# An mLSTM block on one core: the look-ahead normalise and transposes of x in an earlier place

**Profile.** The page is one execution under the profiler, slowest core; times in us unless marked ns, Lnnn a source line. Parts: engine busy times, 40 slices in busy tenths (PEclk is TensorE's granted clock), DMA queues, the critical chain, the costliest instruction groups (busy, mean ns, idle before and its releaser), DMA issues. The chain is left out here.

```text
span 2140.3 us, 37023 instructions
## 1 busy us (share of the span) xinstructions
PE 2069.8 (97%) x12096; PEld 1748.6 (82%) x12096; DVE 1611.2 (75%) x3159; ACT 1211.1 (57%) x2379; POOL 577.9 (27%) x657
## 2 busy tenths in 40 slices
PE   6999999997999999999999999999996999999998
PEld 4888888886888888888888888888875788888886
DVE  7777777775878787877778787878776777777775
ACT  5877778784443434343434434343432777778776
POOL 3221222211233332324232333323241221222211
PEclk9999999999999999999999999999996999999999
DMA  4211222124565564646565655556463111122111
GB/s 157 94 59 59 78 78 78 53 103 135 149 172 161 148 171 138 186 129 180 141 176 155 165 156 153 168 142 181 130 183 106 59 60 59 78 78 78 59 39 59
DMA packets 102157, 254.59 MB, mean 119 GB/s; under 512 B 10368, under 2 KB 19088, under 8 KB 90080
## 3 DMA queue, kind: packets, MB, share of 16 engines
q1 hardware_dynamic: 96608, 244.16, 37.9%
q10 hardware_dynamic: 5328, 9.52, 1.4%
q0 software_dynamic: 176, 0.34, 0.0%
HBM read 169.83 MB, written 84.15 MB: 119 GB/s over the span
## 5 line engine op out<-in xcount | busy, mean ns | idle before, releaser
L396 DVE TENSOR_TENSOR ffn_h_lo<-ffn_hb,ffn_h_hi 128x512 fp32r<-128x512 f32 x512 | 353.2, 690 | 149.9 <-ACT ffn_h_hi L316 143.7
L312 ACT ACTIVATE ffn_hb<-ffn_hb,w_b 128x512 f32<-128x512 f32 x512 | 338.8, 662 | 84.5 <-PE ffn_hb L431 69.3
L316 ACT ACTIVATE ffn_h_hi<-ffn_hb 128x512 fp32r<-128x512 f32 x512 | 307.3, 600 | 16.3
L818 ACT ACTIVATE cell_wt<-cell_wt,cell_cols 128x128 f32<-128x128 f32 x512 | 160.1, 395 | 124.7 <-DVE cell_wt L980 124.7
L728 POOL TENSOR_TENSOR cell_state_bd<-cell_state,w_head_mask 128x260 f32<-128x260 f32 x128 | 100.5, 805 | 280.0 <-DVE cell_state L1014 276.4
L1149 PE MATMUL cell_wb<-vo_hi,cell_xt_hi 128*128 128x512 f32 x384 | 158.8, 413 | 6.4 <-ACT cell_og L798 6.2
L1151 PE MATMUL cell_wb<-vo_lo,cell_xt_hi 128*128 128x512 f32 x384 | 151.0, 393 | 0.0
L1150 PE MATMUL cell_wb<-vo_hi,cell_xt_lo 128*128 128x512 f32 x384 | 150.1, 391 | 0.0
L276 POOL TENSOR_TENSOR ffn_xb<-x_first,w_b_half 128x512 f32<-128x512 f32 x64 | 86.7, 1384 | 232.3 <-DVE out_buffer L363 224.6
L276 POOL TENSOR_TENSOR ffn_xb<-ffn_x_odd,w_b_half 128x512 f32<-128x512 f32 x64 | 87.3, 1396 | 225.0 <-DVE out_buffer L363 225.0
L1230 PEld LDWEIGHTS cell_n_b<-cell_v,cell_a 128*128 128x128 f32 x1024 | 137.8, 196 | 8.9 <-DVE cell_a L987 0.8
(11 more groups left out here) (193 smaller groups left out, 5902.1 us busy)
## 6 DMA issues: line engine op xcount, KB each, us to landing
cell_d_wide<-cell_d_scratch SPq DMA_DIRECT2D x32, 1024.0 KB, 5.9
cell_k_stack<-cell_k_scratch SPq DMA_DIRECT2D x96, 256.0 KB, 4.0
cell_q_stack<-cell_q_scratch SPq DMA_DIRECT2D x96, 256.0 KB, 6.2
x_after_ffn<-out_buffer SPq DMA_DIRECT2D x16, 1024.0 KB, 3.9
x_first<-x_after_ffn SPq DMA_DIRECT2D x32, 512.0 KB, 7.3
out_buffer<-x_after_ffn SPq DMA_DIRECT2D x32, 512.0 KB, 4.1
cell_k_scratch<-cell_k_parts SPq DMA_DIRECT2D x32, 512.0 KB, 6.7
cell_q_scratch<-cell_q_parts SPq DMA_DIRECT2D x32, 512.0 KB, 3.5
```

Source lines behind the costliest of these rows:

```text
L312: nc.scalar.activation(bank[:, :], bank[:, :], ACT.Gelu_apprx_tanh, bias=b1[:, j:j + 1]).then_inc(gelu_done, 1)
L316: nc.scalar.activation(h_hi[:, j % RING], bank[:, :], ACT.Copy).then_inc(h_hi_done, 1)
L396: nc.vector.tensor_tensor(h_lo[:, j % RING], h_bank[j % RING][:, :], as_f32(h_hi[:, j % RING]), ALU.subtract)\
L818: last = nc.scalar.activation(wt[:, g, j, c], wt[:, g, j, c], ACT.Exp, bias=cols[:, n.parity, c, r:r + 1])
```

**Starting point.**

| | before |
|---|---|
| time, median of 3 (lowest to highest) | 2142.71 us (2141.07 to 2143.3) |
| time of the profiled execution / its span | 2142.15 us / 2140.3 us |
| busy share of the span: PE, DVE, ACT, POOL | 97%, 75%, 57%, 27% |
| granted TensorE clock | 0.989 |
| x_norm, L904, from 760 to 1560 us: mean of one, number | 540 ns, 46 |

**Task.**

```
x = x + 0.5 * ffn(layernorm(x))        # low-rank: gelu(x U1 V1 + b1) U2 V2 + b2
x = x + mlstm(layernorm(x))            # the cell: the change is here
x = x + 0.5 * ffn(layernorm(x))
# mlstm: q, k, v, o = projections of x (8 heads, 32 keys, 64 values); gates i, f = soft_cap(x W + b)
#   m' = max(f + m, i); C = exp(f + m - m') C + exp(i - m') k v^T; n likewise
#   h = (q C) / (max(|q n|, exp(-m')) + 1e-6)
#   y = (sigmoid(o) * (layernorm(h) * ln_w + ln_b)) Wout^T
```

**Change tried.** The two x_norm instructions of step n+2 stand behind normalise(n, 0) on VectorE, and the eight transposes of turn(n+2) stand between the last scores and the wait of v_proj(f, 1) on TensorE. No instruction is added or removed.

```diff
@@ VectorE, step
                 attend(n, 1, 0)
                 normalise(n, 0)
+                if ln_ahead:
+                    x_norm(n + 2)
                 if ahead:
                     cols_evac(n + 1)
                 update_state(n, 0)
...
                 h_moments()
                 if ahead:
                     q_low(n + 1)
-                if ln_ahead:
-                    x_norm(n + 2)
                 gated(n, 0)
@@ TensorE, step
                 scores(n, 1, 1)
+                if ln_ahead:
+                    turn(n + 2)
                 if ahead:
                     pe.wait_ge(S["og_tanh_done"], f.count(2, 1))
                     v_proj(f, 1)
...
                 turn_h(n, 0)
-                if ln_ahead:
-                    turn(n + 2)
                 if ahead:
                     og_proj(f, 1)
```

**Predicted.** TensorE was taken to bound each step of some 34 us; 0.35 us lost at the value projection against 0.24 to 0.35 won at the output projection gave 0 to 3 us over 30 steps: 2144 us, range 2136 to 2151.

**Outcome.** New time over old: 1.0071, so slower.

The kernel with both moves took 2158.39 us (2156.29 to 2158.44, 4 runs), against 2142.95 us for the kernel before in the same runs: a ratio of 1.0071, 95% interval 1.0058 to 1.0083. It is slower by about 15 us, where 2144 us had been forecast. The profiled execution took 2156.29 us, with a span of 2154.5 us at a granted clock of 0.990 (0.989 before), so the clock has no part in it.

What follows compares the result with a forecast made beforehand.

Steps and rivals of the forecast that it cites:

- TensorE sets the time, and the transposes cover the wait for the tanh: Before the second value projection on TensorE: 0.79 us of transposes fill 0.44 us empty per step; projection starts 0.35 us later.
- The early normalise of x fits into VectorE's idle time ahead of the copy of the gate columns: On VectorE: two 540 ns instructions just fit a 1.02 us hole; x ready before the transposes, copy hardly moves.
- The output projection would then wait for hot_lo, and the wait moves from one semaphore to another: On TensorE: without 0.79 us of cover, first output projection waits for hot_lo, winning only 0.24 to 0.35 us per step.
- the sum of 0 to 0.1 us per step: Per step on TensorE: 0.35 us lost at value projection, 0.24 to 0.35 won at output projection; 0 to 3 us over 30 steps.
- runs without a break: VectorE's chain from the second state product (1004.85) to hot_lo (1008.44) has no gaps, so output projection starts near 1008.5.
- The strongest way to the other side: VectorE's chain 0.3 to 0.4 us sooner, no longer meeting GpSimd: about 2132 us; faster by over 0.2% had chance 0.2.

**Why the prediction was wrong.**

The main cause: ho, the gated h, of the first chunk became ready sooner, so GpSimd's two products with the output gate came to lie differently, and the second of them held up a tiny addition on VectorE (epsilon, 8 numbers per partition). This meeting lies in the one stretch where TensorE waits for VectorE's result, hot_lo, the low part of the transposed ho. In the second chunk of a step the addition took about 0.7 us instead of 0.32 to 0.41, and 0.17 us where no product is in its way. With both moves kept and the addition written in a form that reads one input from PSUM, the kernel took 2142.68 us instead of 2158.39; with both moves kept and only GpSimd's products started behind the addition, 2141.41 us. With neither move, but the products started so that they meet the addition, it took 2156.39 us, where the kernel before took 2142.32.

Point by point:

- **TensorE sets the time, and the transposes cover the wait for the tanh: right in kind, 0.10 us off in size.** That wait vanished from the trace. The transposes push the value projection back by 0.45 us (from 0.84 to 1.29 us behind the start of the scores), not 0.35, because the four score matmuls take 0.48 us until the next group starts, not 0.4, and the transposes 0.81 us, not 0.79. So 0.36 us per step were empty, not 0.44.
- **The early normalise of x fits into VectorE's idle time ahead of the copy of the gate columns: right.** That copy starts 0.23 us after the start of the scores, before 0.24.
- **The output projection would then wait for hot_lo, and the wait moves from one semaphore to another: right.** In the two kernels with both moves and no meeting the distance from the second state product to the output projection fell from 4.49 to 3.99 and 4.00 us, which makes up for the 0.45 us, less 0.13 us for the start behind a wait (output projection to gates 3.27 and 3.28 us instead of 3.14); their steps take 34.73 and 34.74 us, against 34.70, and their times lie at 2142.68 and 2141.41 us. That the sum of 0 to 0.1 us per step fits these kernels is partly luck: their chain to hot_lo is some 0.15 us shorter than the one it was worked out with, and that offsets the later value projection.
- **VectorE's chain from the state product to hot_lo "runs without a break", so hot_lo would come as late behind the state product as before: this step failed.** The length was taken over unchanged from the trace of before, and it had a hidden wait in it. From the first denominator operation to the end of hot_lo it took 1043.15 - 1039.47 = 3.68 us before and 1050.84 - 1046.83 = 4.01 us after. The idle column showed nothing, since the held-up addition counts as busy. Without a meeting (both moves, the products later) it is 1008.23 - 1004.79 = 3.44 us. With the cover gone, what the meeting adds goes into TensorE's wait. Of the 0.45 to 0.55 us per step by which the sum fell short (0.55 measured, 0 to 0.1 forecast), about 0.35 us is the longer addition, and 0.10 us the later value projection.
- **The strongest way to the other side, a gain of some 10 us, named the meeting of VectorE's small operations with GpSimd's, but only as something that would go away: wrong in sign and size.** Taking the two normalising instructions, 0.92 us, out of VectorE's list ahead of ho moves ho, and GpSimd waits for ho; that consequence was not followed. And with the meeting gone altogether the two moves gain nothing: with the other form of the addition in both kernels, the one with the moves took 2142.68 us and the one without them 2140.48, and its step is no shorter (34.73 against 34.7 us).

The early normalise alone, with the transposes in their old place, was slower still: 2160.79 us. There the state product comes 0.45 us sooner, the addition arrives just as the second product begins, and it takes 1.10 to 1.20 us, once 1.02. The same kernel with the products behind the addition took 2139.68 us. So the loss does not need the moved transposes; their delay even made the meeting shorter.

The Trainium skill, page "SBUF — State Buffer", section "Who interferes with whom", says that VectorE and GpSimd share a pair of SBUF ports, that a tensor_scalar can enter a mode that takes it, and that "Whoever issues first gets the shared pair for the whole instruction; the other fully blocks". The traces agree to 0.03 us: the addition ended at 1047.97 us, the product at 1047.94, and at 1015.10 and 1015.08 with the early normalise alone. That the addition was in this mode is not shown by a row of its own. The section also says that a VectorE instruction with at most one SBUF input, outside those modes, does not contend; the addition with its second input in PSUM took 0.16 us in the middle of a product. The reciprocal right behind the addition, with one input in SBUF, took 0.20 us beside a running product too (at 1040.31 us in the kernel before, the product from 1040.21).

**What to carry to other kernels.**

When work moves within one engine's list, follow what becomes ready sooner, which engine starts on it, and what that engine's instructions will then lie beside. Before using a chain's length from a trace, compare each instruction in it with the fastest of its own form: one that takes 0.41 us here and 0.17 us there is waiting, though the profile counts it as busy. Here a short instruction on the chain that met a long one of GpSimd was cured by its form (2158.39 to 2142.68 us) or by one wait on GpSimd (to 2141.41 us), without touching the large work around it.

**What was not expected of the hardware.**

An addition on 128x8 elements took 0.17 to 1.20 us depending on when GpSimd's 1.28 us product had started, and the profile shows all of it as busy time of VectorE. The loss is not steady in the distance: a state product 0.45 us sooner turned 0.7 us into 1.1 to 1.2 us. The two operations ahead of it on the same 8 numbers, each with one input in PSUM, took 0.15 to 0.17 us throughout.
